# Projections made further ahead in phase 0, kept in weight buffers and dead input, in an eight-core two-layer transformer kernel

**Trace summary.** The page is one execution under the profiler, slowest core; times in us unless marked ns, Lnnn a source line. Parts: engine busy times, 40 slices in busy tenths (PEclk is TensorE's granted clock), DMA queues, the critical chain, the costliest instruction groups (busy, mean ns, idle before and its releaser), DMA issues.

```text
span 2650.0 us, 118236 instructions; the slowest of 8 cores (2620.3 to 2650.0 us)
## 1 busy us (share of the span) xinstructions
PE 2436.5 (92%) x49681; PEld 1510.4 (57%) x49952; DVE 1430.7 (54%) x3294; ACT 2213.0 (84%) x2169; POOL 431.4 (16%) x519
## 2 busy tenths in 40 slices
PE   4998899999999999998999999999799999998797
PEld 2555555556666555665556665656466665665443
DVE  4444445444666665664555565555354555454376
ACT  5998899999888888888888888888788898888531
POOL 2011000001121221211212211121111111102233
PEclk9999999999999999999999999999999999999899
DMA  6143323111222342322143323232422222214544
GB/s 163 39 71 54 66 54 51 31 23 43 55 62 64 67 71 51 71 52 53 41 87 56 70 69 67 48 59 51 90 48 55 56 63 63 59 36 131 99 111 103
DMA packets 238586, 172.58 MB, mean 65 GB/s; under 512 B 203248, under 2 KB 203248, under 8 KB 238064
## 3 DMA queue, kind: packets, MB, share of 16 engines
q0 software_dynamic: 38944, 108.30, 16.4%
q1 hardware_dynamic: 198544, 56.69, 13.3%
q10 hardware_dynamic: 576, 0.02, 0.0%
HBM read 115.95 MB, written 33.55 MB: 56 GB/s over the span
## 4 chain that ended last, share of the span: by engine, by line
PE 85%; issue 5%; ACT 5%; DMA 3%; DVE 1%; DVEq 1%; SPq 0%; another core or an unknown queue 0%; POOLq 0%; ACTq 0%; POOL 0%
PE psO L845 18%; PE psF L881 17%; PE psB L824 12%; PE psF L877 9%; PE psA L824 9%; PE psF L900 7%; PE psF L916 6%; ACT s_pbuf L1113 4%; PE psF L909 1%; PE psF L922 1%; PE psA L826 1%; DMA s_tok<-x 1%; DMA s_x2T<-s_xns 1%; DMA s_aoT<-s_tok 0%; DMA s_tok<-s_xns 0%
## 5 line engine op out<-in xcount | busy, mean ns | idle before, releaser
L1113 ACT ACTIVATE s_pbuf<-psB,s_negb 128x1024 bf16<-128x1024 f32 x1024 | 1141.2, 1114 | 283.5 <-PE psO L845 260.8
L1113 ACT ACTIVATE s_pbuf<-psA,s_negb 128x1024 bf16<-128x1024 f32 x1024 | 1134.8, 1108 | 23.7 <-PE psA L826 23.3
L845 PE MATMUL psO<-s_vaug,s_pbuf 64*128 64x65 bf16 x32768 | 689.6, 191 | 20.8 <-issue 20.3
L845 PEld LDWEIGHTS psO<-s_vaug,s_pbuf 64*128 64x128 bf16 x32768 | 658.2, 95 | 47.2 <-issue 24.2
L881 PE MATMUL psF<-s_tok,s_wset 128*128 128x512 bf16 x2000 | 522.7, 384 | 17.5 <-issue 9.0
L824 PE MATMUL psB<-s_qt,s_kt 64*128 64x256 bf16 x2048 | 398.7, 275 | 54.1 <-ACT s_pbuf L1113 41.7
L824 PE MATMUL psA<-s_qt,s_kt 64*128 64x256 bf16 x2048 | 389.5, 270 | 31.6 <-ACT s_pbuf L1113 5.8
L826 PE MATMUL psB<-s_qt,s_kt 64*128 64x256 bf16 x2048 | 400.4, 276 | 1.0 <-issue 1.0
L826 PE MATMUL psA<-s_qt,s_kt 64*128 64x256 bf16 x2048 | 396.1, 274 | 2.1 <-issue 2.1
L824 PEld LDWEIGHTS psB<-s_qt,s_kt 64*128 64x128 bf16 x2048 | 116.0, 94 | 387.5 <-issue 363.8
L881 PEld LDWEIGHTS psF<-s_tok,s_wset 128*128 128x128 bf16 x2000 | 163.1, 98 | 243.1 <-issue 110.6
(11 more groups left out here) (176 smaller groups left out, 2162.4 us busy)
## 6 DMA issues: line engine op xcount, KB each, us to landing
s_xr<-x POOLq DMA_DIRECT2D x48, 512.0 KB, 5.8
mid<-s_xr POOLq DMA_DIRECT2D x32, 512.0 KB, 3.4
s_tok<-x SPq DMA_DIRECT2D x16, 512.0 KB, 19.0
s_xr<-mid POOLq DMA_DIRECT2D x16, 512.0 KB, 4.1
y<-s_xr POOLq DMA_DIRECT2D x16, 512.0 KB, 4.2
s_tok<-mid POOLq DMA_DIRECT2D x16, 512.0 KB, 7.2
y<-s_tok POOLq DMA_DIRECT2D x16, 512.0 KB, 3.5
s_wset<-wq_a POOLq DMA_DIRECT2D x16, 256.0 KB, 3.9
```

The lines of the kernel that those rows point to most:

```text
L845: mm = q.matmul(psO[:, r * 512 + a * 65:r * 512 + (a + 1) * 65], pbuf[64 * r:64 * r + 64, o:o + 128], vaug[64 * r:64 * r + 64, v0 + hh * 6 ...
L1113: q.activation(pbuf[:, (n % RING) * 1024:(n % RING + 1) * 1024], psS[n % 2][:, :], AF.Exp, bias=negb[:, c % 4:c % 4 + 1], scale=0.125).the ...
```

**Timings so far.**

- median of 3 runs: 2646.65 us
- the profiled execution's own time: 2651.55 us
- span of its slowest core (core 4): 2650.0 us
- spans of the eight cores: 2620.3 to 2650.0 us
- TensorE matmul (PE) busy: 2436.5 us, 92%
- ScalarE (ACT) busy: 2213.0 us, 84%
- VectorE (DVE) busy: 1430.7 us, 54%
- GpSimd (POOL) busy: 431.4 us, 16%
- mean granted TensorE clock of core 4: 0.986
- first exponential of phase 0 starts: 72.58 us

**Reference program.**

```python
def attn_a(x):                               # B=16, S=2048, D=1024, 16 heads of 64
    q, k, v = (split_heads(x @ W.T + b) for W, b in ((Wq, bq), (Wk, bk), (Wv, bv)))
    p = softmax(einsum('bhqd,bhkd->bhqk', q, k) / sqrt(64)) * head_mask
    return merge_heads(einsum('bhqk,bhkd->bhqd', p, v)) @ Wo.T + bo
...                                          # attn_b: the same with its own weights, no biases
def ffn(x):                                  # a 1024x1024 layer, and 8 LoRA experts of rank 16
    base = x @ base_w.T + base_b
    w = softmax(top-2 of (x @ router_w.T + router_b))
    return base + 2 * sum_e w_e * (x @ A_e) @ B_e

x = x + attn_a(layernorm(x)); x = x + ffn(layernorm(x))
x = x + attn_b(layernorm(x)); x = x + ffn(layernorm(x))
```

**Patch.**

- Head pairs are counted through all phases (0 to 31). The queue of projections holds those of up to two coming pairs, instead of the next pair alone. In phase 0 its target is 10 pairs instead of 8, so that pairs 9 and 10, of sequence 1, are projected in phase 0 too. PACE goes from 330 to 415 ns a step in phase 0 and from 590 to 510 in phase 1.
- Pairs 2, 3, 6 and 7 are kept in the buffers of the output projection's and the feed-forward layer's weights (`wow`, `basew`), which are loaded later than before; pairs 9 and 10 in `tok[0]`, the normalized input of sequence 0, after its last projection. They lie there in rows of 1024, so their queries are read with a stride.
- The loads and norms of sequence 1 in phase 0 come every 20 steps instead of 24.
- In the head, the first scores and the first product with the values wait each for their own banks alone; the first pair's q and k evictions go to VectorE where its modelled clock is the earlier one; GpSimd waits by a semaphore in place of a drain between the two operations of a tile's scale; ScalarE runs one tiny exponential at the start.
- Between two pairs, what is left over is drained only where the next pair needs it.

```diff
+AHEAD = 2
+PAIR = 8 * 8 * 216 + 4 * 32 * 56 + 60
+PACE = (415, 510, 590, 590)
+MOST = (600, 850, 850, 850)
+
+
+PLACE = ("even", "odd", "wow", "base", "even", "odd", "wow", "base", "even", "tok", "tok") + ("odd", "even") * 10 + ("odd",)
...
-        by = "scalar" if item[0] == "hT" or item[0] in ("q", "k") and item[1:3] == (0, 0) else "vector"
+        by = "vector"
+        if item[0] == "hT":
+            by = "scalar"
...
-                left = jobs_cost(proj)
-                if first and (self.proj_total - left < proj_target or not tiles):
+                if first and (self.made < proj_target or not tiles):
                     item = first[1]
...
-        s.done[("landed", t)] = 9000 + 2100 * t
+        s.done[("landed", t)] = 8400 + 2100 * t
...
-    s.head = dict(s.evicted)
+    s.done[("wset", 0, 1)] = s.clock["tensor"] + 9000
+    s.made = 0
+    coming = list(range(1, 8 * NP))
+    proj = []
+    s.head = {b: s.in_bank[b][0] for b in range(8)}
...
-            if h < 7:
-                proj = qkv_jobs(p, h + 1)
-            else:
-                proj = qkv_jobs(p + 1, 0, by_group=True) if p + 1 < NP else []
             if p == 3 and h == 7:
                 s.todo += [post_tile(3, t) for t in range(NT)]
                 s.window = 5
                 tails = [("xtail", t) for t in range(NT)]
-            proj_total = s.proj_total = jobs_cost(proj)
             i = 0
             for many in TURNS * 8:
-                if p == 0 and i % 16 == 0:
-                    k = 4 * h + i // 16 - 5
-                    if 0 <= k < 5:
-                        s.add("wffn", k)
-                    elif k == 5:
-                        s.add("bst")
-                    elif 6 <= k < 14 and k % 2 == 0:
-                        s.add("wo_load", (k - 6) // 2)
+                while coming and len({pair_of(j) for j in proj}) < 2:
+                    c = coming.pop(0)
+                    if c >= 2:
+                        proj.append(("wset", c // 8, c % 8))
+                    if c == 9:
+                        proj.append(("ones",))
+                    proj += qkv_jobs(c // 8, c % 8, by_group=c in (16, 24))
+                if (p, h, i) == (0, 4, 0):
+                    s.add("wffn", 0)
+                if (p, h, i) == (0, 5, 0):
+                    s.add("bst")
+                if (p, h) == (0, 7) and i in (8, 16, 24, 32):
+                    s.add("wo_load", i // 8 - 1)
+                if (p, h) == (1, 0) and i in (4, 8, 12, 16):
+                    s.add("wffn", i // 4)
+                    s.done[("wffn", i // 4)] = s.clock["tensor"] + 8000
...
-                if p == 0 and (64 * h + i) % 24 == 0 and tiles:
+                if p == 0 and (64 * h + i) % 20 == 0 and tiles:
                     s.todo.append(tiles.pop(0))
                 target = min(s.spent + many * MOST[p], PACE[p] * (64 * h + i))
-                s.fill(target, proj, proj_total * min(1.0, i / PROJ_END))
+                c = 8 * p + h
+                made = PAIR * (c + min(1.0, i / PROJ_END))
+                if p == 0:
+                    made = max(made, PAIR * (8 + AHEAD) * (64 * h + i) / 512)
+                s.fill(target, proj, made)
                 s.score(first + 1)
                 for n in range(first - 2, first):
                     if n >= 0:
                         s.pv(n)
-            s.drain(proj, keep=len(s.todo) if h < 7 or p == 3 else 0)
+            c = 8 * p + h + 1
+            near = [j for j in proj if pair_of(j) <= c]
+            proj = [j for j in proj if pair_of(j) > c]
+            keep = len(s.todo) if h < 7 or p == 3 else 0
+            if near or len(s.todo) > keep or s.begun and s.begun[0] in ("q", "k", "v", "bound") and pair_of(
+                    (s.begun[0],) + s.begun[1]) <= c:
+                s.drain(near, keep=keep)
...
+    def place_of(kind, c):
+        where = PLACE[c]
+        if where in ("even", "odd"):
+            i = 0 if where == "even" else 1
+            return (qt, i * 2048, 128) if kind == "q" else (kt_, i * 2048, 128) if kind == "k" else (vaug, i * 2080, 130)
+        if where == "tok":
+            o = {("q", 9): 128, ("q", 10): 256, ("k", 9): 384, ("v", 9): 512, ("k", 10): 642, ("v", 10): 770}[(kind, c)]
+            return tok[0], o, 1024
+        b = wow if where == "wow" else basew
+        return b, {"q": 0, "k": 2048, "v": 4096}[kind], 130 if kind == "v" else 128
...
-                if n == 0:
-
-                    w.wait_ge(job_vec, sch.head["vector"])
-                    w.wait_ge(job_act, sch.head["scalar"])
+                if n < 2:
+
+                    evicted(sch.head[2 + 2 * n])
+                    evicted(sch.head[3 + 2 * n])
...
+                        if qs == 128:
+                            queries = qb[64 * r:64 * r + 64, qo + g * 256:qo + (g + 1) * 256]
+                        else:
+                            queries = tok[0][64 * r:64 * r + 64, 2 * g * 1024:(2 * g + 2) * 1024].rearrange(
+                                "p (t j) -> p t j", t=2)[:, :, qo:qo + 128]
+                            out = out.rearrange("p (t j) -> p t j", t=2)
+                        mm = q.matmul(out, keys, queries, start=True, stop=True, tile_position=(64 * r, 0))
...
+                if n == 0:
+                    evicted(sch.head[6])
+                    evicted(sch.head[7])
...
-                    if 8 * p + h >= 2:
-                        w.wait_ge(score_rdy, 64 * (8 * p + h - 1))
-                    o = (h % 2) * 2048 + g * 512
-                    dst = qt if kind == "q" else kt_
+                    before = place_before(8 * p + h)
+                    if before is not None:
+                        w.wait_ge(score_rdy, 64 * (before + 1))
+                    dst = tiles_at(kind, 8 * p + h, 4 * g, 4)
...
+        q.activation(expw[:, 0:2], e2[:, :], AF.Exp, bias=0.0, scale=1.0)
...
+                    w.wait_ge(pv_done, 512)
...
-                q.tensor_tensor(rstd[:, i:i + 1], vare[:, i:i + 1], mhalf[:, :], OP.pow)
-                q.drain()
+                q.tensor_tensor(rstd[:, i:i + 1], vare[:, i:i + 1], mhalf[:, :], OP.pow).then_inc(pow_done, 1)
+                powers += 1
+                q.wait_ge(pow_done, powers)
```

More of the change, by code:

```diff
@@ L14 @@
 AX = mybir.AxisListType.X
+AXY = mybir.AxisListType.XY
 NCORES = 8
@@ L48, with place_before @@
 PROJ_END = 62
-PACE = (330, 590, 590, 590)
-MOST = (500, 850, 850, 850)
+AHEAD = 2
[3 more added lines that the diff above has]
+PLACE = ("even", "odd", "wow", "base", "even", "odd", "wow", "base", "even", "tok", "tok") + ("odd", "even") * 10 + ("odd",)
+def place_before(c):
+    earlier = [d for d in range(c) if PLACE[d] == PLACE[c]]
+    return earlier[-1] if earlier and PLACE[c] != "tok" else None
 def _tile2(m):
@@ L125, in __init__ @@
         self.spent = 0
-        self.proj_total = 0
+        self.made = 0
         self.window = 3
@@ L150, in small @@
             takes = ACT_NORM if name == "norm" and engine == "scalar" else TAKES[name]
+            if name == "rstd" and norm_engine(*item[1:]) == "scalar":
+                takes = 1000
             end = max(self.clock[engine], self.clock["tensor"]) + takes
             self.clock[engine] = end
-        self.done[item] = end
+        self.done[item] = end + 8000 if name == "wset" else end
         if name == "norm":
@@ L182, in matmuls @@
         self.spent += n * COST[kind]
+        if kind in ("q", "k", "v", "bound"):
+            self.made += n * COST[kind]
         self.begun[2] = c + n
@@ L209, in pv @@
         self.clock["tensor"] = t + 255
+        if n % 64 == 63:
+            self.done[("pair", n // 64)] = self.clock["tensor"]
         if n % 8 == 7:
@@ L318, in after @@
                 out.append((("ffn", p, t, 0), True))
+            elif p == 0:
+                out.append((("wffn", 4), False))
         elif kind == "xstore":
@@ L324, in after @@
             out += [(("xT", p, t) if p else ("hT", t), False) for t in range(4 * g, 4 * g + 4)]
+            c = 8 * p + h
+            if c:
+                out.append((("wset", p, h), False))
+            if place_before(c) is not None:
+                out.append((("pair", place_before(c)), False))
+            if PLACE[c] == "tok":
+                out.append((("ones",), False))
+        elif kind == "wset":
+            c = 8 * at[0] + at[1] - 2
+            out.append((("v", c // 8, c % 8, 3), False))
+        elif kind == "ones":
+            out.append((("v", 0, 7, 3), False))
         elif kind == "most":
             out.append((at, False))
+            c = 8 * at[1] + at[2] - 1
+            if c >= 0:
+                out.append((("tb", c // 8, c % 8), True))
         elif kind == "tb":
             out += [(("most", a) + at + (g,), False) for a in "qk" for g in range(4)]
+            c = 8 * at[0] + at[1] - 1
+            if c >= 0:
+                out.append((("bound", c // 8, c % 8), True))
         elif kind == "bound":
@@ L391, in take @@
                     tile.remove(item)
```

(71 more changed lines are left out.)

16 lines of the change are left out of this document (8 added, 8 removed).

**Estimate beforehand.** It took ScalarE to bound phase 0 and TensorE phase 1. Phase 1's 50 us less, phase 0's 27 more and the head's 4 less sum to 27 us off 2647, so 2620 us, in a range of 2590 to 2648.

**After the run.** The kernel now needs 1.3% less time.

The changed kernel took 2612.23 us (median of 4 runs, 2609.26 to 2874.01; the kernel before beside it 2648.29 us). The ratio is 0.987, with a 95% interval of 0.9843 to 0.9898: 34 us faster, by the ratio. Executions in which one die or both ran at a lower granted clock stand at the upper end of every range here and are left out of every ratio.

What follows compares the result with a forecast made beforehand.

Steps and rivals of the forecast that it cites:

- The head should give some 4 us: Head, first exponential about 73 us into the span: earlier scores and evictions taken off ScalarE save some 4 us.
- Phase 1 gives back nearly all of it: Phase 1: two pairs' projections, about 50 us of matmuls, leave, and the phase gets 50 us shorter.
- bound by TensorE: Phase 1: TensorE, not ScalarE, limits the step, 1.24 us each before, and still does after the move.
- 0.55 + 0.59: Phase 1 after the move: TensorE's filler plus everything else on TensorE, 1.14 us a step.
- Phase 0 can't hide all: Phase 0: added filler makes 1.10 us a step against 1.04, some 31 us over 512 steps, taken as 27.
- Phases 2 and 3 and the tail should stay as they are: Phases 2 and 3 and the tail: no change in time expected from the edit.
- The strongest way to the other side: Phase 0: ScalarE waits at filler lumps, clock drops, 1.20 us a step, some 55 us more; kernel about 2650 us.

**Why the prediction came near the time, and for the wrong reasons.**

The prediction was 27 us off 2647, so 2620, and the kernel took 2612.23 beside 2648.29, 34 us less. The direction and the range held. Its steps did not: head and phases 2 and 3 gave 23 us more than it had, phase 0 cost 10 less, and phase 1 gave 29 less. That these nearly cancelled is luck.

**The main cause.** The largest single part of the gain is a wait taken from the head: GpSimd's drain between the two operations of a tile's scale. The semaphore alone, put into the kernel before, gave 12 us (ratio 0.9954, interval 0.9937 to 0.9971); the drain put back into the changed kernel took 11 of the 34 away. From 2 to 9 us more come with the scheduler's condition that a pair's projections wait until the pair in their buffers is done (mean spans of 2610.0 and 2616.7 us with it, 2616.9 to 2620.2 without, both with no pair moved). The two moved pairs, which the change is named for, are worth 5 us by the timed ratios and 9.6 by the mean spans of the profiled executions. This small sum hides a good half and a bad one: with one pair moved instead of two, and fill targets between, the kernel took 2596.89 and 2598.53 us, some 12 less than with both. The rest of the 34 us, between the queue over two pairs, the head's other edits and the buffers' places, wasn't split with certainty; with the drain put back the head was 70.7 us against 73.3 before, so the head's other edits gave 2.6.

**"The head should give some 4 us, from the scores' earlier start and from evictions taken off ScalarE."** This step failed on its cause and its size. The head gave 11.9 us on the mean of eight cores. What it named gave little: the gap from the last eviction of q or k to the first exponential shrank by 1.5 us, on every core (67.07 to 72.58 us before, 59.94 to 63.96 after, on core 4). Another 1.28 us of the 2.6 that stay with the drain back can be the table load, which no longer stands in front of the first norm. The rest came from the other end: GpSimd stood 13.12 us in a drain after its first operation, until 22.53, and its last own transfer, issued at 4.40 us with 17.8 us to landing, came in just before. With the drain back GpSimd's multiply started at 25.89, and that transfer landed at 25.6. In both kernels with the drain, and on all eight cores of each, it ended 0.21 us after the last landing. In the diff the drain was one line among hundreds, and in a list of waits "issue" hides it: 13.1 us on a line whose operation takes 0.26. The chain of waits of the head began with an input load of 17.51 us and had of the drain's line only two short pieces of 0.58 us, so the late start looked like the load's. The Trainium skill's page "GPSIMD Engine Reference", section "2.1 Instruction dispatch", asks for a wait on the producer's completion semaphore between two GpSimd instructions where the second reads partitions that another of GpSimd's own cores wrote in the first. No run here tests that need; such a wait took 0.18 us. The Trainium skill's page "DMA: Bandwidth & Descriptors", section "Anatomy of one DMA — SWDGE (gpsimd) path", has 2.0 us plus the bytes over 436,000 per us for such a transfer, an estimate of 2.6 us for 256 KB. The head measured 10.3 to 17.8 us for such transfers, while sixteen input tiles were loading, and it is this measured time that the drain waited out.

**"Phase 1 gives back nearly all of it, 50 us."** This is the step that failed worst. The work that left was as priced: 337.10 us of filler-bank time in phase 1 before (core 3), 289.00 after, 48 us less. Phase 1 got only 20.7 us shorter (mean of the cores). The windows of the filler banks over phases 0 and 1 of core 3 (PE, PEld, DVE, ACT busy and count, PEclk, DMA share, GB/s), before:

```profile
71.55:622.79 551.24, 214.77 (x1546) 95.87 (x1545) 70.82 (x104) 0.00 (x0) 0.99 0.28 47
622.79:1250.89 628.10, 337.10 (x2217) 154.38 (x2216) 120.01 (x200) 0.00 (x0) 0.99 0.31 62
```

and after:

```profile
62.45:633.75 571.30, 257.94 (x1944) 123.62 (x1945) 89.21 (x131) 0.00 (x0) 0.99 0.25 46
633.75:1236.35 602.60, 289.00 (x1818) 125.88 (x1816) 101.76 (x173) 0.00 (x0) 0.99 0.31 66
```

The loss is all the second pair's. With one pair moved, against none, the filler-bank time of phase 1 fell by 23 us on core 7 (335.60 to 312.37), and phase 1 got 24 us shorter (622.4 to 598.0 on the mean of six cores): for this pair the step was right. With both moved it took 601.2 there, though 24 us more had left (288.58 on core 7).

Phase 1 was not "bound by TensorE" at every step, as the mean of 0.55 + 0.59 had it. A period of two steps takes 2.00 us, by ScalarE, while its filler is up to two or three wide matmuls, and in phase 1 2.23 with five, about 2.5 with six and 2.88 with eight (medians over three cores). Taking matmuls from the periods at the floor gives nothing. And the filler came unevenly: in phase 1 the share of periods at the floor (about 2.05 us or less) rose from 11% to 19%, while 13% were still longer than 2.8 us (15% before; shares over five cores). With one pair moved only 9% were at the floor and 8% longer than 2.8 us, and phase 1 was as short with a pair more to do. That this unevenness is what cost the second pair's 24 us fits these shares, but no run made the fill even; the fill targets changed with the number of pairs.

Three exponentials in the middle of phase 1 after (core 3), around five filler matmuls, show the period above the floor:

```profile
701.99 1.11 ACT L1222 ACTIVATE s_pbuf<-psB,s_negb 128x1024 bf16<-128x1024 f32 x1
702.51 1.25 PE L1011 MATMUL psF<-s_basew,s_x2T 128*128 128x512 bf16 x5
703.00 1.11 ACT L1222 ACTIVATE s_pbuf<-psA,s_negb 128x1024 bf16<-128x1024 f32 x1
704.44 1.11 ACT L1222 ACTIVATE s_pbuf<-psB,s_negb 128x1024 bf16<-128x1024 f32 x1 [0.33 <-PE psO L939]
```

From 701.99 to 704.44 ScalarE waits once, 0.33 us, for the product with the values that stands behind the filler. The second exponential follows 1.01 us after the first, which is the floor of a step.

**"Phase 0 can't hide all", 27 us.** Right in kind, too high in size: 16.8 us longer on the mean. The filler-bank time there rose from 214.77 to 257.94 us on core 3, so 43 us of matmuls cost 20 on that core, and the periods at the floor fell from 47% to 33%. Here too the halves differ: without the move phase 0 took 556.6 us, with one pair 557.8 and with two 569.7 (means of six cores), so it hid the first pair nearly whole and let 12 us of the second show. For both pairs the exchange is about even, 17 us for 21; for the first alone it is 1 us for 24.

**"Phases 2 and 3 and the tail should stay as they are."** They gave 14.8 us. Without the move they kept nearly all of it (1253.3 us with the move undone, 1253.0 with it, 1267.8 before), so it isn't the moved work. A large part lies in the last pair, which took 9.1 us less on the mean. The same drain on GpSimd stood there too: with the semaphore alone, in the kernel before, the last pair took 8.5 us less, though the tail behind it then took 6.1 more. Some 6 us come with the queue over two pairs (1259.6 us with a queue of one pair, 1253.3 with two). The boundary between phases 2 and 3 shows the opposite, a wait exchanged for another. The chain of waits of core 3 before, and then after, at that boundary:

```profile
1847.40 12.62 DMA s_tok<-s_xns
```

```profile
1850.29 18.00 DMA s_wow<-wo_b
```

The wait for the transposed norms went, and the load of the second output weights, which came behind them anyway, now ends last: 163.2 us for the pairs on both sides of the boundary before, 161.9 after, on this core.

**"The strongest way to the other side: 1.20 us a step in phase 0."** It didn't happen: 569.5 us over 512 steps are 1.11 us. The granted clock in phase 0 stayed at 0.98 to 1.00 on every core in both kernels.

**What to carry to other kernels.**

When dependent GpSimd operations stand behind its own transfers, look for a drain first, and put a wait on the producer's own semaphore in its place: the row of the operation after it shows the price as idle time before an instruction with no releaser named. When work moves from a stage bound by one engine to one bound by another, price it per period and not by the mean: removed work pays only in periods above the other engine's floor, and added work is free only where it fits below. And move it in portions: here the first pair gave 24 us for 1, and the second gave nothing for 12, which a run of both alone doesn't show. Read a diff's small edits to the scheduler and to the waits as closely as its headline, since here they carried most of the gain.

**What the runs showed of the hardware.**

- In the head, a drain on GpSimd held until the transfers that GpSimd itself had issued were landed: 13.12 us in the kernel before (next operation at 22.53, landing at about 22.2) and 17.14 us with the drain back in the changed kernel (25.89, 25.6). On all eight cores of both kernels it ended 0.21 us after the last landing. Most of the head's later drains, with none of its transfers under way, cost 0.17 us.
- A drain can also be long with none of GpSimd's transfers under way. In the last pair of the kernel before it held GpSimd for 7.38 us on all eight cores, and 5.59 us on all eight with the drain back in the changed kernel, though the last transfer had landed 9.5 to 11.7 us before it began. It was the first drain after 232 (233) transfers issued by GpSimd; whether that is the reason no run shows.
- Exponentials of 128x1024 that are recorded at 1.11 us each started every 1.00 to 1.01 us when nothing held them, so ScalarE's floor for a step is 1.00 us, not 1.11.
- 43 us of matmuls more in phase 0 and 48 us less in phase 1 changed those phases by 17 and 21 us, less than half of the matmuls' own time on either side. The first half of them changed the phases by 1 and 24 us.
